# Edge preparation of a graph layer: one-hots from bf16 pairs on VectorE, a tree of ranks, earlier first gathers

## What was changed

The degree histogram, the groups, the ranks and the table are built from bf16 operands laid out in pairs, so that the innermost two elements of each operand lie side by side (`two`, `iota_two`, `iota16`). GpSimd no longer multiplies the self-loop flags into the high one-hots, nor two of the three table products: a self-loop's high part is counted from 79 up, so one one-hot of 158 columns carries both, and VectorE makes all three products from a second group one-hot `hot_c`. The sum of a rank over 40 groups is a tree of additions instead of one reduction. The table is filled and read ahead of the ternary weights and of six of the eight turns of W, and GpSimd issues the first two gathers inside the preparation. Group one-hots move into the room of `G`.

```diff
...
+    iota16 = sb(top, "iota16", [P, GROUP], BF16)
+    iota_two = sb(top, "iota_two", [P, PAIRS, 2], BF16)
...
+    s_picked = sem(lay, "rows_picked")
+
+    def gather(pool, t):
+
+        o, j = t.po, t.half
+        nc.gpsimd.tensor_copy(rowc[:, o, :], edge_at[:, bass.ds(j, 1), :].rearrange("p a b -> p (a b)")).then_inc(s_picked, 1)
+        wait_alone(pool, s_picked, j + 1)
+        pool.indirect_dma_start(xg[:, o, :], None, x_in[:, :],
+                                bass.IndirectOffsetOnAxis(ap=rowc[:, o, 0:1], axis=0),
+                                bounds_check=N - 1, oob_is_err=False).then_inc(gathered[o], 16)
+        pool.indirect_dma_start(dg[:, o:o + 1], None, dis_dram[:, :],
+                                bass.IndirectOffsetOnAxis(ap=rowc[:, o, 1:2], axis=0),
+                                bounds_check=NPAD - 1, oob_is_err=False).then_inc(gathered[o], 16)
...
+        group = sb(c, "group", [EP, EC], BF16)
+        two = sb(c, "two", [EP, 7, EC, 2], BF16)
...
-        hot_hi = room[:, :].rearrange("p (c a t) -> p c a t", a=2, t=TILES)
+        hot_hi = room[:, :].rearrange("p (c t) -> p c t", t=2 * TILES)
...
+        G16 = G[0:EP, :].bitcast(BF16)
+        hot_g = G16[:, 0:PAIRS * EC].rearrange("p (t c) -> p t c", c=EC)
+        hot_c = G16[:, PAIRS * EC:2 * PAIRS * EC].rearrange("p (c t) -> p c t", t=PAIRS)
+        run = sb(c, "run", [EP, PAIRS, EC], BF16)
...
-                pool.wait_ge(s_hh, 1)
-                pool.wait_ge(s_parts, 2)
-                nc.gpsimd.tensor_tensor(hot_hi[:, :, 1, :], hot_hi[:, :, 0, :],
-                                        loop[:, :].unsqueeze(2).broadcast_to([EP, EC, TILES]), ALU.mult).then_inc(s_hh, 1)
                 pool.wait_ge(s_mx, 1)
                 nc.gpsimd.partition_all_reduce(small[:, 1:2], small[:, 0:1], P, RMAX).then_inc(s_armx, 1)
-                pool.wait_ge(s_deg, 1)
-                hgc = hot_g[:, :, :].rearrange("p t c -> p c t")
-                pool.wait_ge(s_grp, 1)
-                for n, m in ((0, 4), (1, 5)):
-                    nc.gpsimd.tensor_tensor(vals[:, :, n, :], hgc, fl[:, m, :].unsqueeze(2).broadcast_to([EP, EC, PAIRS]),
-                                            ALU.mult).then_inc(s_val, 1)
+                pool.wait_ge(s_at, 1)
+                pool.wait_ge(s_tab, 16)
+                gather(pool, Tile(0, 0))
+                gather(pool, Tile(0, 2))
...
+                act.wait_ge(s_sum, 1)
+                nc.scalar.activation(degs[:, 0, :], degs[:, 3, :], ACT.Sqrt).then_inc(s_std, 1)
...
+                high(0)
+                high(1)
                 act.wait_ge(s_tt, 1)
                 nc.scalar.activation(w1T[:, :, :].rearrange("p k h -> p (k h)"), pt[:, 0:DC * H], ACT.Copy).then_inc(s_tc, 1)
                 act.wait_ge(s_tt, 2)
                 nc.scalar.activation(w2T[:, :], pt[:, :], ACT.Copy).then_inc(s_tc, 1)
+                for d in range(2, DC):
+                    high(d)
 
...
                         fill_table()
+                        turn_ternary()
...
+                def twice(a):
+                    return a.unsqueeze(2).broadcast_to([EP, a.shape[-1], 2])
+
+                def by_two(a):
+                    return a.rearrange("p (c b) -> p c b", b=2).unsqueeze(1)
+
+                def edges_by(n, m):
+
+                    return two[:, m, :, :].unsqueeze(2).broadcast_to([EP, EC, n // 2, 2])
+
+                def as_two(a):
+                    return a.rearrange("p c (t b) -> p c t b", b=2)
+
+                HI, LO_, DHI, DLO, KEY, GRP, RANK = range(7)
+                st.link(v.scalar_tensor_tensor(out=group[:, :], in0=loop[:, :], scalar=-64.0, in1=fl[:, 4, :],
+                                               op0=ALU.mult, op1=ALU.add))
+                v.tensor_tensor(as_two(hot_g), iota_two[0:EP, :, :].unsqueeze(2).broadcast_to([EP, PAIRS, EC // 2, 2]),
+                                by_two(group[:, :]).broadcast_to([EP, PAIRS, EC // 2, 2]), ALU.is_equal).then_inc(s_grp, 1)
+                v.scalar_tensor_tensor(out=two[:, HI, :, :], in0=twice(loop[:, :]), scalar=float(TILES), in1=twice(fl[:, 0, :]),
+                                       op0=ALU.mult, op1=ALU.add)
+                v.tensor_copy(two[:, LO_:KEY, :, :], fl[:, 1:4, :].unsqueeze(3).broadcast_to([EP, 3, EC, 2]))
+                v.tensor_scalar(two[:, KEY, :, :], twice(fl[:, 5, :]), 1.0, None, ALU.add)
+                st.link(v.tensor_copy(two[:, GRP, :, :], twice(group[:, :])))
                 dve.wait_ge(s_grp, 1)
 
                 hg = hot_g[:, :, :].rearrange("p t c -> p (t c)")
@@ -388,30 +430,45 @@
                 st.link(v.tensor_copy(ends[:, 0, 1:PAIRS], run[:, 0:PAIRS - 1, EC - 1]))
                 st.link(v.tensor_tensor(ends[:, 1, :], run[:, :, EC - 1], ends[:, 0, :], ALU.subtract))
                 v.engine_nop().then_inc(s_tot, 1)
-                v.tensor_tensor(hot_hi[:, :, 0, :], iota[0:EP, 0:TILES].unsqueeze(1).broadcast_to([EP, EC, TILES]),
-                                fl[:, 0, :].unsqueeze(2).broadcast_to([EP, EC, TILES]), ALU.is_equal).then_inc(s_hh, 1)
-                v.tensor_tensor(hot_lo[:, :, :], iota[0:EP, 0:P].unsqueeze(1).broadcast_to([EP, EC, P]),
-                                fl[:, 1, :].unsqueeze(2).broadcast_to([EP, EC, P]), ALU.is_equal).then_inc(s_hot, 1)
-
-                dve.wait_ge(s_rs, 2 * DC)
+                v.tensor_tensor(as_two(hot_lo[:, :, :]), by_two(iota16[0:EP, 0:P]).broadcast_to([EP, EC, P // 2, 2]),
+                                edges_by(P, LO_), ALU.is_equal).then_inc(s_hot, 1)
+                v.tensor_tensor(as_two(hot_hi), by_two(iota16[0:EP, 0:2 * TILES]).broadcast_to([EP, EC, TILES, 2]),
+                                edges_by(2 * TILES, HI), ALU.is_equal).then_inc(s_hh, 1)
+
+                dve.wait_ge(s_rs, DC)
                 st.link(v.tensor_tensor(wsum[:, :], bn[:, :], wsum[:, :], ALU.subtract))
                 v.tensor_scalar(wsum[:, :], wsum[:, :], 1.0 / D, None, ALU.mult).then_inc(s_sh, 1)
                 dve.wait_ge(s_sh, 1)
 
                 st.link(v.scalar_tensor_tensor(out=wabs[:, 1, :], in0=wsum[:, :], scalar=-1.0, in1=wsum[:, :],
                                                op0=ALU.mult, op1=ALU.max))
+                dve.wait_ge(s_rs, 2 * DC)
                 st.link(v.tensor_tensor(wabs[:, 0, :], wabs[:, 0, :], wabs[:, 1, :], ALU.add))
                 v.tensor_reduce(small[:, 0:1], wabs[:, 0, :], AX, ALU.max).then_inc(s_mx, 1)
 
                 dve.wait_ge(s_off, 1)
-                st.link(v.scalar_tensor_tensor(out=base[:, :], in0=pcnt[0:EP, 0:PAIRS], scalar=-1.0, in1=ends[:, 0, :],
-                                               op0=ALU.add, op1=ALU.subtract))
-                st.link(v.tensor_tensor(run[:, :, :], run[:, :, :], base[:, :].unsqueeze(2).broadcast_to([EP, PAIRS, EC]), ALU.add))
+                st.link(v.scalar_tensor_tensor(out=base_two[:, :, :], in0=twice(pcnt[0:EP, 0:PAIRS]), scalar=-1.0,
+                                               in1=twice(ends[:, 0, :]), op0=ALU.add, op1=ALU.subtract))
+                st.link(v.tensor_tensor(as_two(run[:, :, :]), as_two(run[:, :, :]),
+                                        base_two[:, :, :].unsqueeze(2).broadcast_to([EP, PAIRS, EC // 2, 2]), ALU.add))
                 st.link(v.tensor_tensor(run[:, :, :], run[:, :, :], hot_g[:, :, :], ALU.mult))
-                v.tensor_reduce(rank[:, :], run[:, :, :].rearrange("p t c -> p c t"), AX, ALU.add).then_inc(s_rank, 1)
+                for n in (20, 10, 5, 2):
+                    m = 2 * n if n != 2 else 4
+                    st.link(v.tensor_tensor(run[:, 0:n, :], run[:, 0:n, :], run[:, m - n:m, :], ALU.add))
+                st.link(v.tensor_tensor(run[:, 0, :], run[:, 0, :], run[:, 1, :], ALU.add))
+                v.tensor_tensor(two[:, RANK, :, :], twice(run[:, 0, :]), twice(run[:, 4, :]), ALU.add).then_inc(s_rank, 1)
                 v.tensor_reduce(small[:, 6:7], pcnt[:, 48:48 + PAIRS], AX, ALU.max).then_inc(s_rank, 1)
+                v.tensor_tensor(as_two(hot_c), by_two(iota16[0:EP, 0:PAIRS]).broadcast_to([EP, EC, PAIRS // 2, 2]),
+                                edges_by(PAIRS, GRP), ALU.is_equal).then_inc(s_grp, 1)
                 dve.wait_ge(s_rank, 2)
                 st.link(v.tensor_scalar(flags[:, 0:1], small[:, 6:7], float(P), None, ALU.is_gt))
+
+                dve.wait_ge(s_deg, 1)
+                st.link(v.tensor_copy(degs[:, 4, :], pdeg[:, TILES:2 * TILES]))
+                v.scalar_tensor_tensor(out=degs[:, 3, :], in0=pdeg[:, 0:TILES], scalar=1.0, in1=degs[:, 4, :],
+                                       op0=ALU.add, op1=ALU.add).then_inc(s_sum, 1)
+                v.tensor_tensor(as_two(hot_lo[:, :, :]), by_two(iota16[0:EP, 0:P]).broadcast_to([EP, EC, P // 2, 2]),
+                                edges_by(P, RANK), ALU.is_equal).then_inc(s_val, 1)
 
                 dve.wait_ge(s_armx, 1)
```

(131 more changed lines are left out.)

## The computation

```python
def reference(x, src, dst, W, b, ln_g, ln_b, w1, w2):
    def gnn(x, edge_index, W, b):
        loops = jnp.arange(x.shape[0])
        row, col = jnp.concatenate([edge_index, jnp.stack([loops, loops])], axis=1)
        h = x @ W.T + b
        deg = jnp.zeros(x.shape[0]).at[row].add(1.0)
        norm = deg[row] ** -0.5 * deg[col] ** -0.5
        return jax.ops.segment_sum(norm[:, None] * h[col], row, num_segments=x.shape[0])
    x = x + gnn(layernorm(x), jnp.stack([src, dst]), W, b)
    # ffn: layernorm, int8 activations, ternary w1 (64x1024), gelu, ternary w2
    return x + ffn(layernorm(x)[None], ln_g, ln_b, w1, w2)[0]
```

## Where the time went without the edit

| what | before |
|---|---|
| time, median of 3 runs (lowest, highest) | 1539.39 us (1538.77, 1541.1) |
| profiled execution: its time, its span | 1540.2 us, 1538.5 us |
| busy share of the span: TensorE, VectorE, ScalarE, GpSimd | 75%, 86%, 48%, 44% |
| preparation, 0 to 131.6 us: busy TensorE, VectorE, ScalarE, GpSimd | 30.46, 122.01, 41.81, 64.86 us |
| load of a tile of x, 512 KB, median time to land (page, part 6) | 4.5 us |

### Profiler output for the unedited kernel

How to read it: one execution, slowest core, us unless ns; L and a number is a source line. 1 busy time by engine, 2 the same in 40 slices (tenths; PEclk the granted TensorE clock), 3 DMA queues, 4 the chain that set the end, 5 groups by cost and what they waited for, 6 DMA issues and landing times. The chain is left out here.

```text
span 1538.5 us, 25109 instructions
## 1 busy us (share of the span) xinstructions
PE 1158.3 (75%) x7548; PEld 637.3 (41%) x7548; DVE 1322.7 (86%) x2706; ACT 736.8 (48%) x969; POOL 681.4 (44%) x388
## 2 busy tenths in 40 slices
PE   0314996989999999999999999999970488413222
PEld 0313552545555555555555555555530376300000
DVE  8995676999989999989998888988966899778887
ACT  5304451656566665666656666566630499400000
POOL 3662451555655656556566565655540133100000
PEclk9857998999999999999999999999995699755555
DMA  4002240444444444444444444444313499689999
GB/s 153 1 1 96 101 165 24 144 140 140 150 156 154 167 136 150 162 156 159 136 150 162 148 167 136 150 148 150 127 71 112 142 374 378 255 356 367 418 418 382
DMA packets 78554, 273.15 MB, mean 178 GB/s; under 512 B 12052, under 2 KB 12052, under 8 KB 78516
## 3 DMA queue, kind: packets, MB, share of 16 engines
q1 hardware_dynamic: 60212, 210.74, 38.6%
q10 hardware_dynamic: 11264, 40.97, 6.5%
q0 software_dynamic: 7040, 21.00, 4.4%
HBM read 149.74 MB, written 122.92 MB: 177 GB/s over the span
## 5 line engine op out<-in xcount | busy, mean ns | idle before, releaser
L802 PE MATMUL prod<-Whi,yhi 128*128 128x512 f16 x1264 | 376.7, 380 | 0.0
L802 PE MATMUL prod<-Wlo,yhi 128*128 128x512 f16 x1264 | 376.2, 379 | 0.0
L802 PE MATMUL prod<-Whi,ylo 128*128 128x512 f16 x1264 | 376.2, 379 | 0.0
L678 POOL TENSOR_TENSOR hs<-hs,lng 128x1024 f32<-128x1024 f32 x79 | 189.1, 2394 | 102.6 <-ACT hs L732 101.8
L672 POOL TENSOR_TENSOR zglo<-zg,zghi 128x1024 f16<-128x1024 f32 x40 | 85.3, 2132 | 283.4 <-ACT zghi L707 267.3
L680 POOL TENSOR_TENSOR hs<-hs,lnb 128x1024 f32<-128x1024 f32 x79 | 188.6, 2387 | 6.2
L802 PEld LDWEIGHTS prod<-Wlo,yhi 128*128 128x128 f16 x1264 | 123.7, 98 | 149.5 <-issue 0.6
L802 PEld LDWEIGHTS prod<-Whi,ylo 128*128 128x128 f16 x1264 | 123.6, 98 | 149.2
L786 PE MATMUL zT<-ident,z 128*128 128x128 f32 x632 | 152.9, 285 | 28.3 <-ACT z L697 26.5
L802 PEld LDWEIGHTS prod<-Whi,yhi 128*128 128x128 f16 x1264 | 120.0, 98 | 129.4 <-issue 0.2
L855 DVE SCALAR_TENSOR_TENSOR mask<-vs,brk 128x1024 f32<-128x1024 f32 (+1 forms) x75 | 150.8, 2010 | 1.9 <-ACT vs L741 1.9
(11 more groups left out here) (254 smaller groups left out, 2060.1 us busy)
## 6 DMA issues: line engine op xcount, KB each, us to landing
xs<-in_x SPq DMA_DIRECT2D x78, 512.0 KB, 4.5
x_rows<-x SPq DMA_DIRECT2D x78, 512.0 KB, 2.9
h_rows<-hs SPq DMA_DIRECT2D x78, 512.0 KB, 4.4
h_in<-h_rows SPq DMA_DIRECT2D x78, 512.0 KB, 5.1
x_resident<-x_rows SPq DMA_DIRECT2D x40, 512.0 KB, 14.2
out_rows<-x_resident ACTq DMA_DIRECT2D x40, 512.0 KB, 5.8
o_x<-x_rows SPq DMA_DIRECT2D x38, 512.0 KB, 6.6
out_rows<-o_x ACTq DMA_DIRECT2D x38, 512.0 KB, 6.6
```

What stands on the lines that cost most here:

```text
L678: nc.gpsimd.tensor_tensor(hs[:, b.slot, :], hs[:, b.slot, :], lng[:, :], ALU.mult).then_inc(S["h1_ready"], 1)
L802: last = nc.tensor.matmul(prod[t.odd][:, hh], y[:, t.odd, dd], W[:, d, hh], start=(d == 0 and y is yhi and W is Whi), stop=(d == DC - 1 an ...
```

## Measured

Run time went down by 3.0%.

| what | before | after |
|---|---|---|
| time, median (lowest, highest) | 1540.24 us (1538.77, 1542.03), 4 runs | 1495.74 us (1495.02, 1496.39), 4 runs |
| ratio, 95% interval | | 0.9704 [0.9691, 0.9717] |
| span of the profiled execution | 1538.5 us | 1492.4 us |
| end of the preparation | 131.64 us | 92.07 us |
| from there to TensorE's first turn of the layers | 17.15 us | 13.48 us |

The change makes the kernel 44.5 us faster. In the traces 39.6 us lie in the preparation and 3.7 us in the head of the layers; from there to the end of the layers nothing more is gained (1143.74 - 1100.46 = 43.3). The two profiled spans differ by 46.1 us; the other 2.8 us lie behind the layers, where the change touches nothing and single runs differ by as much.

What follows compares the result with a forecast made beforehand. The prediction took VectorE's work in the preparation as the bound: 50 us less there, about 10 us back behind the last product, 5 us more in the layers' head, total 45 us, so 1495 us, range 1486 to 1511.

Steps and rivals of the forecast that it cites:

- the preparation is one path on which VectorE's time counts one for one: Preparation ahead of the tile loop: VectorE busy from 4.5 us almost to 131.6 us, so time saved comes off the end.
- bf16 in pairs takes half the time per element: VectorE's wide two-input operations: half of float32's 1.05 ns an element; the two low one-hots alone save 13.5 us.
- the 1.87 ns an element of a strided product: Slower case: four-dimensional pair patterns run at this rate, 73,000 elements cost nearly 100 us more than reckoned, time 1592 us.
- 50 us of VectorE's work ahead of the table would go: VectorE in the preparation: 29 us of stalls plus 21 us from shorter operations, new work taken off.
- 29 us of it are stalls beside GpSimd: Three stretches of the preparation where VectorE stands still while GpSimd works: 13.2, 7.6 and 8.6 us go.
- about 10 us come back behind the last product: End of preparation: table's hundred matmuls, ternary weights and six of eight turns follow one another, costing about 10 us.
- the head of the layers then hangs on the x load and its chain alone, for 5 us: Start of the layers: early gathers end VectorE's 9.55 us wait; x load (4.5 us) and chain remain, 5 us gained.
- without any gain from pairs the time would be 1532 us: Whole kernel: if bf16 pairs bring no speed, 40 us return, giving 1532 us; one chance in ten.

## Afterwards

### Why the prediction was right, and where a step missed

The measured cause: the one-hots and table products read bf16 pairs. With the types of the index operands alone put back to float32, everything else of the change kept, the kernel took 1525.65 us against 1495.74, so about 30 of the 44.5 us hang on the type; in the traces the preparation ended 28.4 us later. This takes the type off last, with GpSimd idle already; what the type alone would give beside GpSimd's products, no run shows. Of the rest, the running sums and the rank tree give 8.1 us by their durations (4.33 + 4.33 + 7.13 before, 2.24 + 2.24 + 3.25 after; no run takes them back), about 3 us in the preparation are left for all else together (131.64 - 120.44 - 8.1), and about 4 us come from the early gathers.

- That the preparation is one path on which VectorE's time counts one for one: right up to the last table product, but for a wait. The preparation ended at 92.07 us (forecast near 92), and the layers' last product moved by 43.3 us, what the preparation and the head of the layers gained. The wait is 2.75 us in which VectorE now stands for ScalarE's sums of W; the prediction put it at nothing.
- That bf16 in pairs takes half the time per element: right, and in four-dimensional patterns with an innermost length of two, for which the prediction had feared the 1.87 ns an element of a strided product. A one-hot of 12800 took 6.82 us in bf16 (0.53 ns an element) and 13.49 us with float32 indices, one of 15800 took 8.38 and 16.61. The Trainium skill, "VectorE: DVE Perf Modes" (What auto-detection actually checks), has two elements a cycle when every tensor is 16-bit with step one; this trace agrees, with 0.53 ns an element. One float32 operand was enough to lose it: with one input of the products in float32 the three took 12.78 us instead of 6.53. The layout counts beside the type: the last addition of the rank tree reads bf16 numbers twice each and took 0.37 us for 200, where 100 neighbours took 0.21 us. No run keeps bf16 and drops the pairs in the wide operations.
- That 50 us of VectorE's work ahead of the table would go: measured 47.6 (the last product ended at 110.73 us before, at 63.09 after); the wait of 2.75 us covers the difference.
- That 29 us of it are stalls beside GpSimd: right as a gross term, as the operation on eight numbers that had stood still beside GpSimd fell from 13.38 to 0.16 us. But GpSimd's work came back as VectorE's own. With float32 indices and GpSimd as idle as in the change the preparation still ended at 120.44 us, so that GpSimd's freed work, the self-loops in the high part and the new order are together worth only those 3 us, net, without the pairs. With two products given back to GpSimd in the changed kernel, VectorE's one-hot stretched from 6.82 to 13.23 us again and the preparation ended 7.2 us later. The Trainium skill, "SBUF — State Buffer" (Who interferes with whom), says that a VectorE instruction with two inputs in SBUF contends with a GpSimd instruction that reads SBUF, and calls the ports they share an exclusive lock; the traces agree, as the durations fit engines that take whole turns.
- That about 10 us come back behind the last product: 8.1 us (29.0 against 20.9), since the table's matmuls, the ternary weights and six turns follow one another.
- That the head of the layers then hangs on the x load and its chain alone, for 5 us: this step missed, twice. The gain that it reckoned was too small: with gathers early and nothing else in the way the head falls from 17.15 to 7.93 us, by 9.2, as the load of x runs beside the statistics of the gathered rows and VectorE waited 0.66 us for it and not 4.5. And a wait that it did not have took most of this back: GpSimd's first subtraction started 5.6 us after its last input, so the head became only 3.7 us shorter. That 3.7 lies near 5 is luck. With one subtraction of 16 elements issued on GpSimd earlier, in the preparation where nothing waited for it, the head fell from 13.48 to 7.93 us and the kernel took 1491.23 us. With two of the table products back on GpSimd the head was 7.9 us too. In the kernel before, those products paid this price inside the preparation, where they began 7.06 us after GpSimd's all-reduce with nothing left to wait for; taking them away moved the price into the head. The Trainium skill, "GPSIMD Engine Reference" (Instruction dispatch), tells of a load of about 6 us at the first call of a freshly loaded routine, with no instruction in the profile; the 5.6 us here are near it, 7.06 and 7.75 us above it, and no run shows the load itself.
- That without any gain from pairs the time would be 1532 us: its own terms, 45 us gained of which 40 return, give 1539.4 - 45 + 40 = 1534 us. 1525.65 us with the indices in float32, and the 8.1 us of the running sums still won, come to 1533.8 and agree with that.

The terms came out 2.4 us short ahead of the table, 1.9 us better behind it and 1.3 us short in the head: 43.3 us in the traces against 45, and 44.5 us in the run times. That the forecast met the time within a microsecond owes something to luck.

### What to carry to other kernels

Before work is shared with GpSimd, look whether VectorE's two-input operations beside it stretch by the length of GpSimd's: then the engines take turns, and a way out is to make VectorE's operations shorter, here by laying 16-bit operands out so that two neighbours lie side by side, every operand of them. When an engine loses work, look at the first thing it does afterwards: its start-up price may now stand on the critical path, and a tiny operation in an idle stretch takes it off. An engine that becomes idle in one stretch shows where the next order of work lies: 21 us of VectorE's 92.

### What the runs showed of the hardware that was not expected

- GpSimd's first two-input operation behind its all-reduce began 5.6 us late in the layers (97.55 to 103.19), and 7.75 us after the gather ahead of it when it was a subtraction of 16 elements. In the kernel before it was the table products, 7.06 us after the all-reduce, though a product of the same kind had run ahead of the all-reduce. It did not begin late where the gathers stood in the layers, with 8.13 us of waiting between them and it, nor where two products stood 9.96 us of waiting behind the all-reduce. Why the 18 us of idle time ahead of the inputs (79.6 to 97.55) did not hide it in the changed kernel is open; the end of a block lies between them there.
- A record of GpSimd holds the turns of VectorE, so its duration is not its work. With two products on bf16 neighbours given back to GpSimd, both together were recorded with 20.37 us, VectorE's one-hot of 6.82 us among them, so an estimate is 6.8 us each; in the kernel before the two had 30.69 us, a one-hot of 13.49 us among them, so 8.6 us each and not 15.
